# Loading x of an image as two sets of 64 partitions in place of two column parts on 128

**Profiler page.** One profiled execution on the slowest core, in us unless ns is written; L12 is line 12 of the kernel. 1 busy time (PEld: TensorE's weight loads), 2 busy tenths in 40 slices (PEclk: granted clock), 3 DMA queues, 4 the chain that ended last, 5 costly groups with the idle time before them and its releaser, 6 DMA issues.

```text
span 1729.7 us, 143083 instructions
## 1 busy us (share of the span) xinstructions
PE 1592.9 (92%) x58896; PEld 1219.8 (71%) x58896; DVE 1453.4 (84%) x3052; ACT 1507.5 (87%) x2613; POOL 563.9 (33%) x1054
## 2 busy tenths in 40 slices
PE   6899999999999985899999999999999999999993
PEld 6899899999999983566666666666666666666661
DVE  1688888888888863699999999999999999999994
ACT  2799999999999976799999999999999999999993
POOL 0000000000000001255555555555555555555555
PEclk9899999999999997999999999999999999999996
DMA  6699999989999964799999999999999999999995
GB/s 201 208 281 288 287 298 288 287 287 285 287 285 289 284 172 128 197 309 308 310 310 314 307 312 297 322 307 314 311 309 296 323 310 307 313 304 318 310 293 143
DMA packets 310480, 488.59 MB, mean 282 GB/s; under 512 B 36521, under 2 KB 242345, under 8 KB 310441
## 3 DMA queue, kind: packets, MB, share of 16 engines
q1 hardware_dynamic: 260232, 351.54, 68.6%
q0 software_dynamic: 50208, 136.52, 21.6%
HBM read 317.25 MB, written 170.66 MB: 282 GB/s over the span
## 4 chain that ended last, share of the span: by engine, by line
PE 80%; DMA 11%; issue 6%; SPq 2%; POOL 0%; ACT 0%; DVE 0%; POOLq 0%; DVEq 0%; ACTq 0%
PE banks L660 16%; PE banks L514 14%; PE banks L673 14%; DMA y<-in_x_dram 11%; PE banks L643 10%; PE banks L705 9%; PE banks L525 9%; PE banks L688 9%; SPq L334 1%; SPq L366 1%; PE banks L617 0%; PE banks L600 0%; DMA out_dram<-z 0%; POOL out_dram L464 0%; DVE z L1083 0%
## 5 line engine op out<-in xcount | busy, mean ns | idle before, releaser
L464 POOL DMA_DIRECT2D out_dram<-z x1038 | 557.7, 538 | 497.4 <-DVE z L1026 205.3
L514 PE MATMUL banks<-bands,y 64*64 64x70 f32 x16384 | 477.6, 224 | 48.0 <-DMA y<-in_x_dram 31.4
L514 PEld LDWEIGHTS banks<-bands,y 64*64 64x64 f32 x16384 | 452.9, 134 | 61.5 <-issue 60.5
L525 PE MATMUL banks<-sums,x_rows 64*64 64x70 f32 x16384 | 485.8, 223 | 6.7 <-issue 6.1
L525 PEld LDWEIGHTS banks<-sums,x_rows 64*64 64x64 f32 x16384 | 456.8, 132 | 10.8 <-issue 6.7
L858 ACT ACTIVATE y<-banks,b_scaled,lnw_col 128x512 f32<-128x512 f32 x520 | 414.7, 797 | 0.0
L1083 DVE TENSOR_TENSOR z<-banks,y 128x512 f32<-128x512 f32 x520 | 334.4, 685 | 80.4 <-PE banks L705 29.6
L854 ACT ACTIVATE y_sq<-banks,b_cent 128x512 f32<-128x512 f32 x520 | 365.6, 703 | 7.3 <-PE banks L673 6.8
L643 PEld LDWEIGHTS banks<-w_cent,m_rows 64*64 64x64 f32 x10400 | 223.2, 135 | 163.8 <-issue 154.2
L848 ACT ACTIVATE q_sb<-banks,row_w 128x320 f32<-128x320 f32 x520 | 248.9, 538 | 92.1 <-PE banks L643 88.8
L660 PE MATMUL banks<-x_rows,w_cent 64*64 64x512 f32 x2080 | 296.5, 616 | 24.4 <-issue 18.4
(11 more groups left out here) (40 smaller groups left out, 1272.6 us busy)
## 6 DMA issues: line engine op xcount, KB each, us to landing
x_rows<-in_x_dram SPq DMA_DIRECT2D x520, 256.0 KB, 5.3
out_dram<-z POOLq DMA_DIRECT2D x1038, 128.0 KB
y<-in_x_dram SPq DMA_DIRECT2D x256, 512.0 KB, 5.4
m_scratch<-m_out SPq DMA_DIRECT2D x128, 259.0 KB, 5.0
m_rows<-m_scratch SPq DMA_DIRECT2D x130, 194.2 KB, 4.5
m_rows<-m_scratch SPq DMA_DIRECT2D x130, 129.5 KB, 4.6
x_rows<-in_x_dram SPq DMA_DIRECT2D x8, 192.0 KB
sums<-in_bands_dram SPq DMA_DIRECT2D x1, 536.0 KB, 9.7
```

The lines of the kernel that those rows point to most:

```text
L464: pool.dma_start(out[b, :, bass.ds(low + g, 1), :].rearrange("c h w -> c (h w)"), z[g * C:(g + 1) * C, u if r >= 0 else 1 - u, t, :]).then ...
L514: last = nc.tensor.matmul(h_bank(q)[HB * c:HB * c + HB, :, HB * k + at:HB * k + at + n], x_in[rows, s, k, P * q + HB * c:P * q + HB * c + HB],
L525: last = nc.tensor.matmul(w_bank(v)[HB * c:HB * c + HB, :, HB * (k // 2) + at:HB * (k // 2) + at + QW], hfilt[rows, s % 2, q, 1 - f, P * b ...
```

**Starting point.**

| | us |
|---|---|
| time, median of 3 runs (lowest, highest) | 1736.59 (1732.54, 1741.18) |
| the profiled execution's own time | 1731.36 |
| its span in the trace | 1729.7 |
| TensorE busy (matmul) | 1592.9 |
| ScalarE busy | 1507.5 |
| VectorE busy | 1453.4 |
| GpSimd busy | 563.9 |
| HBM read / written | 317.25 MB / 170.66 MB |

**Reference program.**

```python
aW, dW = _dwt_last(x)
_, u_LH = _dwt_axis(aW, -2)
u_HL, _ = _dwt_axis(dW, -2)
gm = jnp.sqrt(u_LH ** 2 + u_HL ** 2 + 1e-08)
g = 1.0 / (1.0 + gm ** 2 / _K ** 2)
u_k = x + up(g * u_LH) + up(g * u_HL)
y = jnp.einsum('bchw,oc->bohw', u_k, conv_w) + conv_b[None, :, None, None]
t = jnp.moveaxis(y, 1, -1)
t = (t - mu) / jnp.sqrt(var + _LN_EPS) * ln_w + ln_b
return jnp.moveaxis(jax.nn.relu(t), -1, 1)
```

**Change tried.** Each image is still loaded in two transfers of the same size into the same buffer. Before, transfer h held the columns 256h to 256h+255 of all 128 partitions; after, it holds the partitions 64h to 64h+63 with all 512 columns. The waits follow: the first transfer is issued when the upper H pieces of the image two before are done (semaphore `upper_done[1]`, or `first_done` for the very first), the second when all its H units are done, as before. On TensorE `upper` waits for the first set ahead of its first H unit, and `lower` for the second set ahead of its own.

```diff
             def load_image(i, u, h):
-                cols = slice(W // 2 * h, W // 2 * h + W // 2)
-                sp.dma_start(x_in[:, u, :, cols], x_img[i, :, :, cols]).then_inc(x_landed[u][h], 16)
+                rows = slice(HB * h, HB * h + HB)
+                sp.dma_start(x_in[rows, u], x_img[i, rows]).then_inc(x_landed[u][h], 16)
...
                 i = XB * p + k
-                sp.wait_ge(h_done, NB * (i - PB) + NB // 2)
+                if isinstance(i, int) and i == PB:
+                    sp.wait_ge(first_done, 2)
+                else:
+                    sp.wait_ge(upper_done[1], i - PB)
                 load_image(i, k % PB, 0)
...
-                if q % 2 == 0:
-                    pe.wait_ge(x_landed[k][q // 2], 16 * i4 + 16)
+                if q == 0:
+                    pe.wait_ge(x_landed[k][0], 16 * i4 + 16)
...
                         pe.wait_ge(upper_done[n // 8], NIMG if whole else PB * i4 + s + 1)
+                    if n == 0:
+                        pe.wait_ge(x_landed[v][1], 16 * (i4 if s < PB - 1 else i4 + 1) + 16)
                     pe.sem_inc(unit_open, 1)
```

**Outcome.** New time over old: 1.073, so slower.

The changed kernel takes 1855.1 us (median of 4 runs, 1849.9 to 1865.9) against 1736.8 us before (median of 4 runs): a ratio of 1.073, 95% interval 1.069 to 1.076, or 118 us more. The profiled execution has a span of 1848.2 us.

The account below looks back on a forecast made before the run. The transfer queue was taken to bound the filter stage: 1.04 us more per image, 132 us in all, 1869 us. With perhaps a third back by overlap, +88 us, it predicted 1825 us, range 1750 to 1875.

Parts of the forecast that it names:

- What bounds the stage: Filter stage: transfers (93.4% busy) and engines are nearly level, so the transfer queue, without room to grow, then bounds the stage.
- The size of the sum: Filter stage, per image: x 4.46 us at 235 GB/s plus store 1.19 us, 5.65 us; 132 us more in all, without overlap.
- The step that failed: Filter stage: store and neighbouring set overlap in part, so perhaps a third of the 132 us comes back, leaving +88 us.
- What it removes: Filter stage: upper set goes about 0.3 us earlier; even with no TensorE idle time, some 32 us would be the limit.
- The strongest way to the other side: Filter stage: 235 GB/s comes from channels 1 MB apart, so longer pieces shorten the queue's work, 1720 us; chance of faster 0.12.

**Why the prediction was right, and which of its terms were off.**

**What bounds the stage.** The prediction said that transfers and engines were nearly level in the filter stage and that the queue would become the limit. It did: in 420 us of that stage the queue's busy share rose from 93.4% to 102.2%, TensorE's busy time fell from 397.7 to 326.3 us, its pauses of over 0.25 us all ended just after a load of x had landed, and an image took 5.71 us in place of 4.62.

**The main cause: each load of x writes only the lower or only the upper 64 partitions, and such loads moved 215 GB/s with the queue full where those on 128 partitions moved 336.** (Both rates are of the first loads of x, the one of the changed kernel, the other of the kernel before.) With the old column parts, piece size and waits, and only each load split into the two halves of the partitions, the kernel before took 1842.95 us in place of 1732.5: 110 us of the 118 us that the whole change costs. All transfer engines stay occupied, but a 2 KB packet takes 155 ns in the median. In a pair of kernels that issue both loads late and differ only in which 64 partitions a load writes, packets took 156 ns on the halves and 84 ns on every other partition, and the times were 2056.3 and 1860.7 us (a part of this gap is a lower granted clock of TensorE with the halves). The cost comes from which partitions a transfer covers, not from how many or in what pieces.

The Trainium skill states a mechanism for this: by "SBUF — State Buffer", section "Door 1: The DMA port swizzle", bit 6 of the partition's number picks one of the two ports of a cluster, so partitions 0 to 63 reach 8 of 16 ports and have an asymptote of about 218 GB/s. This case's trace agrees: 215 GB/s in the first loads of the changed kernel, and every other partition, which by that rule reaches all ports, restores the 84 ns. The ports themselves are in no record of these traces. By the Trainium skill, the same page, section "Can I just issue two DMAs to hit both halves?", two transfers to the two halves serialise, with only 6% gained. This case's trace agrees as far as the two halves, one behind the other in one queue, moved 215 GB/s in these first loads and not 336; the 6% itself is shown by no run here.

**The size of the sum.** Predicted were 4.46 us for x (at 235 GB/s) and 1.19 us for the store, 5.65 us per image and 132 us in all before any overlap. By the packets it is 4.71 and 1.00 us, 5.71 in sum, and the filter stage grew by 135.8 us in the traces. The two terms were off by +0.25 and -0.19 us and nearly cancelled, which was luck. The 1.19 us were what a load of x at 336 GB/s leaves of the queue's 4.31 us per image before; by the packets before, x took 3.48 us and the store 0.77, and the store rose to 1.00 with the change. The rate of 235 GB/s came from loads that read 64 channels 1 MB apart; the change's own loads, which read neighbouring rows, went at 215 GB/s alone.

**The step that failed: a third of it would come back by overlap of the store and the neighbouring set.** The filter stage gave nothing back, 135.8 us against 132 without any overlap. At the 215 GB/s of the change's own first loads and the store's 0.77 us of before, an image would take 4.88 + 0.77 = 5.65 us without overlap; it took 5.71. That the whole kernel lost only 118 us in the medians, and 118.5 in the traces, comes from after that stage: 1091.8 us before, 1074.5 after in these two executions. There the granted clock was 0.80 and 0.94 in the first two stretches of 60 us before, 0.86 and 1.00 after, so TensorE was at its lower level (1.2 GHz) for about 31 us (60 x 2 x 0.20 + 60 x 2 x 0.06) against 17 us. How much of the 17.3 us that makes was not tried; in the kernel with the old column parts split into halves that part took 1094.3 us (1845.5 - 751.2), so it isn't a gain of loading halves as such. Over all eight traces of this case it took 1091 to 1094 us in the four whose mean clock in its first 120 us was 0.87 to 0.89, and 1074 to 1085 us in the four at 0.90 to 0.93, which fits the clock but does not show that it is the cause. The predicted 1825 us had put 44 us on overlap; none came, and the 17 us behind the stage, which the prediction did not have, kept the miss to 30 us.

**What it removes.** The prediction took TensorE's idle time, some 32 us of the stage, as the most that the change could win back. None of it was won. The earlier issue of the first set, put at 0.3 us, was lost in a landing time that went from 5.4 to 8.0 us.

**The strongest way to the other side** was that the low rate in the kernel before came from reading channels 1 MB apart and not from the 64 partitions, with 1720 us. It fell with the first loads of the changed kernel, which read neighbouring rows and moved 215 GB/s.

**Still open:** the 12 us between the changed kernel (1855.1) and the kernel before with split loads (1842.95); their ratios to the kernel before, 1.069 to 1.076 and 1.060 to 1.070, just touch. The latter alternates between the halves twice as often, moves 242 against 233 GB/s, and so may overlap them a little; no run isolates it. Whether four buffers would help the changed kernel is open too, since with four TensorE's pauses followed loads of its instructions. So is what loads of every other partition would cost with the earlier issue of the kernel before.

**What to carry to other kernels.**

When a queue has little room left in a stage (here 93.4% busy), the shape of a load's target is a cost in itself: look in the trace for a load of the same kernel that covers the same partitions, and take its rate with the queue full, before counting on longer pieces or an earlier start. Cutting a load by partitions into a lower and an upper half lengthened its packets here (1 KB from 46 to 69 ns, 2 KB from 84 to 155 ns); cutting it by columns or by blocks keeps 128 partitions. It did so where such loads took most of the queue's time (4.71 of 5.71 us per image). In the mixing stage (1000 to 1100 us of the kernel before) the loads of x write 64 partitions too, but they run beside the stores of the output, and their 4 KB packets took 159 ns in the median (222.8 in the mean), per byte about what the 2 KB packets on 128 or on every other partition took in the filter stage (84 ns, 102 to 107 in the mean). A finer wait is worth its fraction of a microsecond only if the transfer behind it does not get slower.

**What the runs showed of the hardware that was not expected.**

Doubling TensorE's unrolled loop from two images to four, with hardly a change in the work, raised the instruction loads from 26 to 301 packets of 16 KB (0.43 to 4.93 MB), and TensorE sat idle for 155.6 of 400 us ahead of its H units alone, up to 6.6 us at a time. All its 44 pauses of over 1 us there ended 1.2 to 2.3 us after such a packet had arrived; in the changed kernel no such packet came between 130 and 550 us. All three kernels with that loop took 2504 to 2560 us, whatever their loads.

In a kernel with longer pauses of TensorE, its clock was lower too. In the kernel that loads the two halves late and waits for both, TensorE's waits for x were up to 4.1 us, and the granted clock of the filter stage was 0.83 to 0.87, where before it was 1.00 (busy time by stretch, the fourth of six stretches of 70 us of this kernel; the clock is the third number from the end):

```profile
340.00:410.00 70.00, 49.73 (x2478) 48.69 (x2474) 39.09 (x76) 43.28 (x67) 0.00 (x0) 0.85 0.83 190
```

In the changed kernel, whose waits for x were at most 2.4 us, it stayed at 1.00 from 130 to 550 us; in the kernel before with split loads, with waits of at most 1.8 us but 72 of them, two of its six stretches had 0.95. So the length of a wait alone does not tell where the clock falls.
